# Windowed attention on TensorE: scores in 64 by 32 parts of the array, values in 64 by 64 parts and two halves

### What does this kernel compute?

```python
x = attn_layer(shift_tokens(x), ...) + x
x = ffn_layer(shift_tokens(x), ...) + x

def attn_layer(x, Wqkv, qs, ksc, Wo):            # HEADS = 16, DIM_HEAD = 64, WINDOW = 32
    q, k, v = split heads of x @ Wqkv            # Wqkv: 128 x 3072
    q, k = l2norm(q) * qs, l2norm(k) * ksc
    q, k = rotary(q) with scale, rotary(k) with 1 / scale
    out = local_attention(q, k, v)               # each window of 32 queries sees 64 keys: its own and the 32 before
    return out @ Wo                              # Wo: 1024 x 128

def local_attention(q, k, v):
    sim = einsum('bhwie,bhwje->bhwij', bq, bk2) * 8.0        # masked
    return einsum('bhwij,bhwje->bhwie', softmax(sim), bv2)
```

### Which lines change?

Scores: one matmul a head and window, 64 of them a tile in place of 32, each with 64 rows and 32 columns of the array. The two heads of a pair lie in different rows and write different banks; the score groups lie in `sb` in another order, by which the probabilities are then turned and taken. Values: one matmul a head and window, 64 in place of 32, each with 64 rows and 64 columns of the array and 32 moving columns. They are made in two halves. The first half stands between the two matmuls of the q projection, the second behind the turning of q; between the halves the two row parts change the bank of `ub` that they write, and TensorE waits for the last matmul of the first half (`half_done`). ScalarE's copies become one of 128 by 1024 each, of q (`qt`) and of probabilities (`pt`), in place of two of 64 by 1024. The output projection moves behind the turning of k, VectorE's `add_stream` behind `normalise` and `cosines`. The second bank's mask matmul moves behind the waits of the scores.

```diff
@@ -865,8 +865,8 @@
         w_loaded = layer_loaded
         wo_sb = outer_sb("wo_sb", [P, PAIRS, P])
         qk_scales = outer_sb("qk_scales", [P, DEPTH, 4, DIM_HEAD])
-        qbd = outer_sb("qbd", [P, PAIRS, NW, 2, WINDOW])
-        ptbd = outer_sb("ptbd", [P, PAIRS, 2, 2, 2 * WINDOW])
+        qt = outer_sb("qt", [P, PAIRS, P])
+        pt = outer_sb("pt", [P, PAIRS, 2 * 2, WINDOW])
         kt = [outer_sb(f"kt{s}", [P, PAIRS, KW]) for s in range(2)]
         v_even = [outer_sb(f"v_even{s}", [P, INNER]) for s in range(2)]
 
@@ -1300,11 +1298,11 @@
                             n = count_of(l, c, k)
                             if mlp and k == 3:
                                 add_ffn(f, place_of(c, 2))
-                            if 4 in on:
-                                add_stream(n - 4, tile_at(c, k, 4))
                             if 1 in on:
                                 normalise(n - 1, 0, parity(k, 1))
                                 cosines(n - 1, 0, parity(k, 1))
+                            if 4 in on:
+                                add_stream(n - 4, tile_at(c, k, 4))
                             if mlp and k in (1, 2):
                                 hidden(f, k)
                             if 1 in on:
@@ -1381,11 +1379,7 @@
                     def take_q(n):
                         a.wait_ge(turn_full[0], done(n))
                         a.wait_ge(sc_full, done(n - 1))
-                        for h in range(2):
-                            rows = slice(h * half, (h + 1) * half)
-                            last = a.activation(qbd[rows, :, :, h, :],
-                                                tb[rows, :].rearrange("p (a w q) -> p a w q", a=PAIRS, w=NW), ACT.Copy)
-                        last.then_inc(turn_taken[0], 1)
+                        a.activation(qt[:], tb[:].rearrange("p (a t) -> p a t", a=PAIRS), ACT.Copy).then_inc(turn_taken[0], 1)
 
                     def take_k(n, s):
                         a.wait_ge(turn_full[1], done(n))
@@ -1408,11 +1402,7 @@
                     def take_pt(n):
                         a.wait_ge(pt_full, done(n))
                         a.wait_ge(pv_full, done(n - 1))
-                        for w in range(2):
-                            rows = slice(w * half, (w + 1) * half)
-                            last = a.activation(ptbd[rows, :, :, w, :],
-                                                ub[rows, :].rearrange("p (a g q) -> p a g q", a=PAIRS, g=2), ACT.Copy)
-                        last.then_inc(pt_taken, 1)
+                        a.activation(pt[:].rearrange("p a e q -> p (a e q)"), ub[:], ACT.Copy).then_inc(pt_taken, 1)
 
                     def take_o(n):
                         a.wait_ge(pv_full, done(n))
@@ -1451,7 +1441,7 @@
                         for k, on in enumerate(live):
                             n = count_of(l, c, k)
                             if joins(l, c) and k == 1:
-                                a.wait_ge(inits, 4)
+                                a.wait_ge(inits, 2)
                             if 0 in on:
                                 shift_tile(n, l, c, tile_at(c, k, 0), k)
                             if 3 in on:
@@ -1505,6 +1495,8 @@
                             cols = slice(p * INNER + r * BANK, p * INNER + (r + 1) * BANK)
                             last = pe.matmul(pj[:, r * BANK:(r + 1) * BANK], xs[s][:], wqkv_sb[:, cols], start=True,
                                              stop=True)
+                            if r == 0 and between is not None:
+                                values(between, parity(s, 4), 0)
                         last.then_inc(proj_full[p], 1)
 
                     def turn_qk(n, p):
@@ -1520,21 +1512,26 @@
                         pe.wait_ge(sc_taken, done(n - 1))
                         which = 0 if first else 1
                         for r in range(2):
+                            if r == 1:
+                                for p in range(2):
+                                    pe.wait_ge(turn_taken[p], done(n))
+                                pe.wait_ge(halo_made, done(n))
                             pe.matmul(sb_[:, r * BANK:(r + 1) * BANK], ident_bf[:],
                                       wmask[:, which:which + 1, :].broadcast_to([P, BANK // P, P]),
                                       start=True, stop=False, skip_group_check=True)
-                        for p in range(2):
-                            pe.wait_ge(turn_taken[p], done(n))
-                        pe.wait_ge(halo_made, done(n))
-                        for pair in range(PAIRS):
-                            for g in range(2):
-                                for w in range(2):
-                                    win = 2 * w + g
-                                    col = (2 * pair + w) * 2 * WINDOW
-                                    last = pe.matmul(sb_[64 * g:64 * g + 64, col:col + 2 * WINDOW],
-                                                     qbd[:, pair, win, :, :].rearrange("p h q -> p (h q)"),
-                                                     kt[s][:, pair, win * WINDOW:win * WINDOW + 2 * WINDOW],
-                                                     start=False, stop=True, skip_group_check=True)
+
+                        for a in range(PAIRS // 2):
+                            for w in range(2):
+                                for g in range(2):
+                                    for e in range(2):
+                                        win, pair, row = 2 * w + g, 2 * a + e, (2 * g + e) * WINDOW
+                                        for h in range(2):
+                                            dims = slice(64 * h, 64 * h + 64)
+                                            col = h * BANK + (2 * a + w) * 2 * WINDOW
+                                            last = pe.matmul(sb_[row:row + WINDOW, col:col + 2 * WINDOW],
+                                                             qt[dims, pair, win * WINDOW:(win + 1) * WINDOW],
+                                                             kt[s][dims, pair, win * WINDOW:win * WINDOW + 2 * WINDOW],
+                                                             start=False, stop=True, skip_group_check=True)
                         last.then_inc(sc_full, 1)
 
                     def turn_probs(n):
@@ -1546,21 +1543,26 @@
                                                 probs[:].rearrange("p g k -> p (g k)")[:, a * P:(a + 1) * P], ident[:])
                         last.then_inc(pt_full, 1)
 
-                    def values(n, s):
+                    def await_values(n):
                         pe.wait_ge(pt_taken, done(n))
                         pe.wait_ge(odd_made, odd_done(n))
                         pe.wait_ge(v_made, done(n))
-                        for pair in range(PAIRS):
+
+                    def values(n, s, part):
+
+                        for a in range(PAIRS // 2):
                             for g in range(2):
                                 vals = (v_odd if g == 0 else v_even)[s]
                                 for h in range(2):
-                                    dst = ub[64 * h:64 * h + 64, pair * P:(pair + 1) * P].rearrange(
-                                        "p (w g q) -> p w g q", g=2, q=WINDOW)[:, :, g, :]
-                                    col = pair * P + h * DIM_HEAD
-                                    last = pe.matmul(dst, vals[:, col:col + DIM_HEAD],
-                                                     ptbd[:, pair, g, :, h * WINDOW:(h + 1) * WINDOW],
-                                                     start=True, stop=True, skip_group_check=True)
-                        last.then_inc(pv_full, 1)
+                                    for w in range(2):
+                                        pair, win = a + (w ^ part) * (PAIRS // 2), 2 * w + g
+                                        keys = slice(64 * w, 64 * w + 64)
+                                        out_col, col = pair * P + win * WINDOW, pair * P + h * DIM_HEAD
+                                        last = pe.matmul(ub[64 * h:64 * h + 64, out_col:out_col + WINDOW],
+                                                         vals[keys, col:col + DIM_HEAD],
+                                                         pt[keys, h * (PAIRS // 2) + pair // 2, 2 * g + pair % 2, :],
+                                                         start=True, stop=True, skip_group_check=True)
+                        last.then_inc(pv_full if part == 1 else half_done, 1)
 
                     def project_out(n):
                         pe.wait_ge(pv_taken, done(n))
@@ -1615,11 +1617,13 @@
                         for k, on in enumerate(live):
                             n = count_of(l, c, k)
                             if 4 in on:
-                                values(n - 4, parity(k, 4))
+                                await_values(n - 4)
                             if 0 in on:
```

(24 more changed lines are left out.)

### What does the profiler show before the change?

How to read it: one execution, slowest core, us unless ns; L and a number is a source line. 1 busy time by engine, 2 the same in 40 slices (tenths; PEclk the granted TensorE clock), 3 DMA queues, 4 the chain that set the end, 5 groups by cost and what they waited for, 6 DMA issues and landing times. The chain is left out here.

```text
span 2195.8 us, 54297 instructions
## 1 busy us (share of the span) xinstructions
PE 2109.6 (96%) x21396; PEld 1306.9 (60%) x21396; DVE 1943.7 (89%) x2648; ACT 1763.6 (80%) x2142; POOL 1152.2 (52%) x507
## 2 busy tenths in 40 slices
PE   7999999995999999999999999999999999999996
PEld 3333333323666666666666666666676666666663
DVE  7899999535999999999999999999999999999984
ACT  2455656784889999899998899988999989998873
POOL 2100000005767666676676676666766667666650
PEclk8999999998999999999999999999999999999998
DMA  5011200000111111111111111111111111111111
GB/s 149 25 34 34 82 6 7 2 1 25 40 40 38 51 46 34 44 37 49 50 37 43 30 49 56 34 40 30 58 50 37 34 34 55 49 40 32 40 31 29
DMA packets 54961, 87.98 MB, mean 40 GB/s; under 512 B 16373, under 2 KB 37683, under 8 KB 54707
## 3 DMA queue, kind: packets, MB, share of 16 engines
q1 hardware_dynamic: 54707, 84.46, 13.8%
HBM read 29.51 MB, written 4.19 MB: 15 GB/s over the span
## 5 line engine op out<-in xcount | busy, mean ns | idle before, releaser
L1056 POOL TENSOR_TENSOR prod_s<-qk_n,tab 128x1024 f32<-128x1024 f32 x192 | 450.4, 2367 | 506.7 <-DVE qk_n L1212 506.7
L1506 PE MATMUL pj<-wqkv_sb,xs 128*128 128x512 f32 x1152 | 568.2, 616 | 9.8 <-ACT xs L1361 4.7
L1151 POOL TENSOR_TENSOR rnorm<-ssum,minus_half 128x32 f32<-128x32 f32 x96 | 521.2, 5430 | 9.2 <-issue 7.5
L705 ACT ACTIVATE probs<-st 128x1024 f32<-128x1024 f32 (+3 forms) x320 | 273.7, 894 | 170.4 <-PE st L792 89.7
L625 DVE TENSOR_REDUCE mpart<-sc 128x1 f32<-128x512 f32 (+3 forms) x560 | 337.4, 668 | 32.3 <-PE sc L770 16.1
L1506 PEld LDWEIGHTS pj<-wqkv_sb,xs 128*128 128x128 f32 x1152 | 196.9, 191 | 169.6 <-issue 156.5
L1219 DVE TENSOR_TENSOR prod_c<-qk_n,tab 128x1024 f32<-128x1024 f32 x192 | 234.6, 1222 | 4.0 <-POOL tab L1144 0.7
L1226 DVE TENSOR_TENSOR prod_c<-prod_c,prod_s 128x1024 f32<-128x1024 f32 x192 | 234.8, 1223 | 3.3
L1200 DVE TENSOR_REDUCE ssum<-squares 128x16 f32<-128x1024 f32 x192 | 224.7, 1211 | 4.0 <-ACT squares L1372 4.0
L1515 PEld LDWEIGHTS tb<-ident,prod_c 128*128 128x128 f32 x1536 | 176.1, 141 | 84.7 <-issue 84.5
L1372 ACT ACTIVATE squares<-pj 128x1024 f32<-128x1024 f32 x192 | 196.7, 1024 | 28.2 <-PE pj L1506 25.9
(11 more groups left out here) (159 smaller groups left out, 3782.2 us busy)
## 6 DMA issues: line engine op xcount, KB each, us to landing
v_odd<-v_even SPq DMA_DIRECT2D x96, 384.0 KB, 3.5
v_odd<-v_even SPq DMA_DIRECT2D x96, 128.0 KB, 3.4
wqkv_sb<-in_L_ffn_Wqkv_dram SPq DMA_DIRECT2D x18, 512.0 KB, 3.7
q_rows<-q_parts SPq DMA_DIRECT2D x48, 96.0 KB
k_rows<-k_parts SPq DMA_DIRECT2D x9, 384.0 KB
wo_sb<-in_L_ffn_Wo_dram SPq DMA_DIRECT2D x6, 512.0 KB, 4.1
rot<-const_rot_dram SPq DMA_DIRECT2D x1, 2048.0 KB, 11.5
w_sb<-in_L_ffn_W_dram SPq DMA_DIRECT2D x6, 341.0 KB
```

The source lines that it names most:

```text
L705: a.activation(probs[n % 2][:, 2 * r:2 * r + 2, off:BANK], st_bank[r][:, :, off:BANK], ACT.Exp, scale=float(DK) ** -0.5).then_inc(exp_done ...
L1056: eng.tensor_tensor(dst[:, :, ::-1, :], src, table.broadcast_to([P, HEADS, 2, DIM_HEAD // 2]), ALU.mult).then_inc(sin_done[p], 1)
L1151: g.tensor_tensor(rnorm[:].rearrange("p k h -> p (k h)"), ssum[:].rearrange("p k h -> p (k h)"), minus_half[:, 0:2 * HEADS], ALU.pow).then ...
L1506: last = pe.matmul(pj[:, r * BANK:(r + 1) * BANK], xs[s][:], wqkv_sb[:, cols], start=True, stop=True)
```

### What were the times without the change?

| what | value |
|---|---|
| median of three runs | 2200.58 us (2197.61 to 2202.32) |
| the profiled execution | 2197.67 us |
| its span in the profile | 2195.8 us |
| granted TensorE clock, mean | 0.985 |
| TensorE (PE) matmuls busy | 2109.6 us, 96% |
| VectorE (DVE) busy | 1943.7 us, 89% |
| ScalarE (ACT) busy | 1763.6 us, 80% |
| GpSimd (POOL) busy | 1152.2 us, 52% |

### What was expected?

TensorE was taken to set the pace in the layers, its step falling about 1.5 us, with VectorE next, capping the gain at 96 us; with VectorE's own waits left, about 70 us remained, giving 2,132 us, range 2,095 to 2,225.

### Faster or slower?

Slower: a run takes 21.7% more time than it did.

The changed kernel takes 2674.74 us, median of four runs (2673.83 to 2681.47), against 2199.1 us, the median of four runs of the kernel before: a ratio of 1.2168, with a 95% interval of 1.2142 to 1.2194. It is 476 us slower. The profiled execution spans 2672.5 us.

A forecast was written before the change was run, and what follows sets the result against it.

The forecast's parts named there:

- TensorE bounds the layers, VectorE is the next limit with about 96 us to give: In the layers: TensorE busy 198.5 of 200 us; VectorE, 12 us idle in 200, caps the gain at 6%, 96 us.
- Scores in 1.3 us: TensorE's scores in one step: 128 records on eight array parts instead of two, 1.3 us in place of 2.06.
- Values in 1.3 us: TensorE's values in one step: 128 records of half the moving columns on four parts, 1.3 us instead of 2.0.
- ScalarE loses two copies of 1.01 us: ScalarE, each tile: two copies of 1.01 us go, so it stops being near the limit.
- The rival, about 2,550 us if each record keeps its 29 to 32 ns: TensorE's small records: no row overlap, 128 more a tile add 3.8 us to each of 96 tiles; slower had chance 0.22.

### Why was the prediction wrong?

The forecast was 2,132 us (2,095 to 2,225) and faster; the kernel took 2,675 us, 22% slower.

- **What set the time was not priced: the order of the work.** The prediction summed what the products would save on TensorE and took it that all else would keep its place, so the new places of the values, the output projection and the stream add stand in it at nothing. This step failed: the new order is the main cause of the loss. The new small matmuls in the old order took 2,235 us, the old full-height matmuls in the new order 2,781 us, and both changes together 2,675 us. The second half of the values ended 6.3 us behind the v projection in the step read, in place of 2. ScalarE's copy of them waits 4.5 us a step (152 us in 34 steps), and behind it in ScalarE's own line stand the copies of q and the gelu, for which TensorE and VectorE then wait. TensorE, idle for 1.5 us of 200 before, was idle for 40. From 1000 to 1760 us, 34 steps, it waited 85 us for work behind that copy (46 for the feed-forward product of the gelu, 39 for the q copy), and another 41 us for ScalarE to empty the v projection, since the q projection now follows it at once. Putting only the halves back at the head of the step gave 2,336 us; putting only the output projection and the stream add back gave 2,491 us (one run each). Over the whole kernel TensorE's idle time grew by 380 us and its busy time by 97 us, although the scores took less: after a wait of 5.1 us its granted clock was 0.63 over 5 us, and four records took 3.73 us in place of 1.88.
- **TensorE bounds the layers, VectorE is the next limit with about 96 us to give.** This fits what was measured in the old order. With the scores alone in small parts VectorE rose from 188 to 192 us busy of 200, and 33 us were gained. (A step was 16.9 us on average, not the 16.2 of the one step read; the sum does not use it.)
- **Scores in 1.3 us.** In the old order they took 1.42 us, 128 records at 11 ns, in place of 2.06: side by side on eight parts, as was said, a little mis-sized. It gives 0.64 us a step and, with one q copy in place of two and nothing else changed, a kernel of 2,169 us.
- **Values in 1.3 us.** This step failed. With both halves at the head of the step they took 2.38 us in place of 2.01, and as the only change they made the kernel 59 us slower (2,261 us). Twice as many records, each of half the moving columns, started every 14.6 ns where 64-column records had started every 31 ns, so the work of both halves was 1.9 us; the wait between the halves, which swap banks, added some 0.4 us. By the trace a record of 128 columns on the whole array takes 112 ns, so by an estimate from it 32 columns on one of four parts would be 7 ns and 64 columns 14: the 14.6 ns measured are near the price of 64. The Trainium skill, page "TensorEngine Tiling (Array Packing)", section "Instruction Overhead", says that a matmul of one column takes as long as one of 60, and warns against taking the tiling factor from a dimension that is already small. The trace agrees for the values, at 14.6 ns a record. It does not show the rule: the score records came every 11 ns where the same estimate gives 7, so a smallest distance between records of 11 to 15 ns, whatever their columns, fits as well, and no run varied the column count by itself.
- **ScalarE loses two copies of 1.01 us.** They did go, but no run shows apart what it brought. In the new order the small products together with the single copies took 106 us less than the old products with the old copies (2,675 against 2,781 us), so there the copies may have counted; in the old order they took 35 us more.
- **The rival, about 2,550 us if each record keeps its 29 to 32 ns.** It came near the time and was wrong in its reason: the small records took 11 and 14.6 ns, and TensorE's work in the step did not grow by 3.8 us. It was waiting that grew, so its nearness is luck.

Besides the waits there are stops in or near runs of small matmuls that no engine's work ends. The kernel before has none from 700 to 1700 us; the changed one has 17.1 us of them. The traces tie them to the DMA queue that brings instructions, in packets of 16 KB. From 600 to 2000 us each of the 27 stops of the changed kernel (29 us) ended 2.2 to 3.0 us after such a packet had begun, where a moment taken at random lies so in 11% of cases and TensorE's other waits ended so in 20 of 126. With both small products in the old order it was 38 of 39 stops (39 us, more than the 35 us by which that kernel is slower), with the small values alone 5 of 5. The stop of 2.00 us in the changed kernel that ended at 1548.10 is an example: the one packet that any queue began from 1545 to 1548.1 is of this queue. So most of these stops look like TensorE waiting for instructions to arrive; no run changed their supply. The bytes alone don't order the runs: 2.13 MB in the same stretch before, 2.72 MB in the changed kernel, 3.44 MB with both small products in the old order, and 2.87 MB with the scores alone, which had only 8 us of stops.

Open stays how much of the loss of the small values in the old order (59 us alone, 35 us net with the scores) is due to the `nop` that carried the waits in those runs.

### What carries over to other kernels?

When a change saves time on one engine and also moves its work, price the moves first: follow each moved result to the engine that copies it, and see what stands behind that copy in its program order. In this software pipeline, whose three busiest engines were over 90% busy, a result that came 4 us later in a step, with the moves that went with it, cost a fifth of the time. Split such a change, and take the part that gains alone: here the scores, whose records kept their 64 moving columns and need no second half: 33 us, or 1.6%.

### What did the runs show of the hardware?

- Row parts work side by side, not only column parts: 128 score records of 64 moving columns on eight parts (two by rows, four by columns) started every 11 ns, where 64 records on two column parts started every 32 ns. Four times the parts gave 2.9 times the rate. Four column parts with no help from the rows would come to 14 ns, by an estimate from the 112 ns of 128 columns on the whole array.
- Halving the moving columns from 64 to 32 while doubling the records and the parts saved almost nothing: 1.9 us for both halves against 2.01 us.
- A wait for the engine's own last matmul (carried by a `nop`), between two runs of small parts that swap banks, made the second half start some 0.4 us later than the pace of the records would have it (the last eight of the first half began at 1407.37, at 0.12 us for each eight, and the second half at 1407.85); 0.18 us of that is idle in the profile.
- Runs of small matmuls had stops that no engine's work ended, mostly of 0.2 to 2.3 us, at most 3.8. With the small values alone they came only at the turn of the layer loop; with both small products they fell into the scores of many steps. In the changed kernel all 27 from 600 to 2000 us ended 2.2 to 3.0 us after a 16 KB packet of the instruction queue had begun.
- Idle time of TensorE was followed by a lower granted clock: after 5.11 us of idle time it was 0.63 of full over 5 us, and four records of 512 columns took 3.73 us in place of 1.88; after stops of 0.79 and 2.29 us it was 0.50 for 5 us.
